# A mixture-of-experts tail with 71 instead of 72 tiles, and partner gathers issued ahead of scatters

## The chip, the cores and the metric

The kernel runs on one core of one Trainium2 chip. The metric is device time in microseconds (us); the time given for a kernel is the median of its runs. The engines are PE (matmul), VectorE (DVE), ScalarE (ACT), GpSimd (POOL) and SyncE (SP), each with a queue of its own that it works off in order; they hand work to each other with semaphores. DMAs are issued by SP, by ScalarE and, where they gather or scatter by a list of row numbers, by GpSimd.

## What is computed

Attention over 256 tokens of each of 16 batches, then a router that chooses two of eight experts for each of the 4096 tokens, a shared expert, and a residual. The change lies in the sum over the experts:

```python
logits = x @ router_w
top_val, top_idx = jax.lax.top_k(logits, K)                      # K = 2 of E = 8
probs = zeros.at[arange(T)[:, None], top_idx].set(sigmoid(top_val))
xin = probs.T[:, :, None] * x[None]
gu = jnp.einsum('etd,edf->etf', xin, gate_up_w)                  # d = 512, f = 2 * 256
gate, up = jnp.split(gu, 2, axis=-1)
h = silu(gate) * up
expert_out = jnp.einsum('eti,eid->etd', h, down_w)
combined = shared + expert_out.sum(axis=0)                       # and x + combined is returned
```

## The kernel before

The program has three blocks, one after the other. The first is the attention of 16 batches; beside it SP clears a table of expert rows in DRAM, a sixteenth in each batch (`clear_rows`). The second is the shared expert; beside it VectorE sorts the tokens by expert, and GpSimd scatters what belongs to each slot (row, weight, partner, output row) to a table in DRAM, which is loaded into `slot_info`. It also leaves, for each token, its hidden row and the sum of shared expert and residual side by side in `rows_ext`.

The third block, the expert block, works on tiles of 128 slots. Every expert's slots are filled up to whole tiles, so 2 x 4096 rows and 8 experts take a number of tiles that depends on the data; `NT` is the number for which the program is written, and tiles beyond those in use are padding, whose slots name row 0 and no partner and no output row (`NOWHERE`, which the bounds check of the DMA leaves out).

Each token has two slots. For the slot that comes first in the order of tiles, its expert's result plus the shared part is stored to `expert_rows`. For the one that comes second, the stored row of the first (its partner) is fetched and added, and the sum is scattered to the output. So a partner lies in an earlier tile or earlier in the order; tile 0 has none.

The work on tile n is spread over the engines:

- GpSimd gathers 128 rows of 4 KB of `rows_ext` into `rows_in` (line 1353, six buffers, three tiles ahead), the partner rows into `partner_rows` (line 1364, two buffers) and scatters `rows_final` (line 1371, two buffers). Its steps are written out by hand in lines 1381 to 1387.
- VectorE scales the rows (1397), multiplies gate and up to `act_h` (`combine`, 1405), copies the turned h (1413), adds the shared part for the store (`add_rest`, 1421) and adds the partner rows (`add_partner`, 1429). Its step n, lines 1435 to 1445, runs add_rest of tile n-2, copy_h of n-1, add_partner of n-2, combine of n, scale_rows of n+2, in this order.
- ScalarE copies the turned rows (1453) and takes the silu (1460), once for each tile.
- SP stores `rows_out` to `expert_rows` (1476).
- PE runs gate-up (1506, eight matmuls), with the turning of h of the tile before (1515, two) in its middle, then turns the next rows (1494, four), then down of the tile before (1525, four).

The partner gather of tile n waits until the rows of tile n-1 are stored (`stored`), and until the addition of tile n-2 has freed its buffer (`final_ready`). The scatter of tile n waits for the addition of tile n. The addition waits for its partner rows and for the scatter of tile n-2. Loops over tiles on ScalarE, SP and PE go through `tiles` (1328): four steps written out, a loop, and the last steps written out.

Of the kernel before, what the change touches and what calls it, by code (L numbers as in the profile page):

```python
# [29 lines left out]
F32 = mybir.dt.float32  # L30
# [3 lines left out]
P = 128  # L34
# [54 lines left out]
def build(nc, x, cond, wq, wo, router_w, gate_up_w, down_w, sh_gate_w, sh_up_w, sh_down_w, out):  # L89
    B, D, T = x.shape  # L90
    E, _, F2 = gate_up_w.shape
    I = F2 // 2
    KD = D // P
# [3 lines left out]
    TOKENS = B * D  # L97
# [5 lines left out]
    with ctx:  # L103
        def sb(name, shape, dt=F32):
            return ctx.enter_context(nc.sbuf_tensor(name, shape, dt))

        def sem(name):
            return ctx.enter_context(nc.semaphore(name))
# [1 line left out]
        bank = [ctx.enter_context(nc.psum_tensor(f"bank{i}", [P, BANK], F32)) for i in range(8)]  # L110
        rows_ext = nc.dram_tensor("rows_ext_dram", [TOKENS, 2, T], F32)

        NT = -(-(2 * TOKENS + E * (P - 1)) // (4 * P)) * 4
        expert_rows = nc.dram_tensor("expert_rows_dram", [NT * P, T], F32)
        hidT_dram = nc.dram_tensor("hidT_dram", [B, P, KT, D], F32)

        ident = sb("ident", [P, P])
# [117 lines left out]
        def exists(kind, g, du):  # L235

            return not (kind == PENULT and g + du > 3) and not (kind == LAST and g + du > 1)
# [27 lines left out]
        def _(sp):  # L265
# [11 lines left out]

            def clear_rows(b):

                n = NT * P // B  # L280
                r = -(-n // P) + 1
                while n % r:
                    r = r + 1
                dst = expert_rows[bass.ds(b * n, n), :].rearrange("(p r) t -> p r t", r=r)
                sp.dma_start(dst, zero_rows[0:n // r, :].unsqueeze(1).broadcast_to([n // r, r, T]))\
                    .then_inc(rows_cleared, 16)
# [86 lines left out]
            def body(b, kind, par):  # L373
                for g in range(G):
                    if g == 0 and exists(kind, 1, 3):
                        load_x(b + 2, par)
                    if g == 0 and kind == LAST:
                        sp.wait_ge(qm_ready, UNITS)
                        for dst, src in zip(shared_raw, (sh_gate_w, sh_up_w, sh_down_w)):
                            sp.dma_start(dst, src.rearrange("(k p) i -> p k i", p=P)).then_inc(shared_loaded, 16)  # L380
                    if exists(kind, g, 2):
                        load_stacks(*place(b, par, g, 2))
                        load_mask_row(*place(b, par, g, 2))
                    if g == 1 and kind != FIRST:
                        store_hidden(b - 1, [(name, misc_count(b, kind, name)) for name in ("prev_hid0", "prev_hid1")])
                    if exists(kind, g, 3):
                        store_split(*place(b, par, g, 3), 0)
                    if exists(kind, g, 1):
                        name = f"max{1 - g}"
                        load_max(*place(b, par, g, 1)[1:], name, misc_count(b, kind, name))  # L390
                    if exists(kind, g, 3):
                        store_split(*place(b, par, g, 3), 1)
                    if g == 1 and kind != FIRST:
                        store_turned(b - 1, [(name, misc_count(b, kind, name)) for name in ("prev_hidT0", "prev_hidT1")])
                    if g == 0:
                        clear_rows(b)
# [10 lines left out]
        def _(pool):  # L407
# [48 lines left out]
            def body(b, kind, par):  # L456
                for g in range(G):
                    for k in range(1, NQ):
                        if k == 2 and exists(kind, g, 3):
                            b3, _, g3 = place(b, par, g, 3)  # L460
                            lower(b3, g3)
                        for pair in range(2):
                            add_probs(b, g, k, pair)
# [411 lines left out]
        experts_loaded = sem("experts_loaded")  # L875
        slot_info = sb("slot_info", [P, NT, 4], I32)
        tile_expert = sb("tile_expert", [1, NT], I32)
        slot_table = nc.dram_tensor("slot_table_dram", [P * NT, 4], I32)

# [3 lines left out]
        with shared:  # L883
            def rb(name, shape, dt=F32):
                return shared.enter_context(nc.sbuf_tensor(name, shape, dt))
# [6 lines left out]

            assert TOKENS < NOWHERE and NT * P < NOWHERE
            expert_no = rb("expert_no", [P, TT, E])
# [395 lines left out]
        with experts:  # L1290
# [3 lines left out]
            def esem(name):  # L1294
                return experts.enter_context(nc.semaphore(name))
# [28 lines left out]
            stored = [esem(f"stored{i}") for i in range(2)]  # L1324
            final_scattered = [esem(f"final_scattered{i}") for i in range(2)]
            block3 = experts.enter_context(nc.Block())

            def tiles(eng, step):

                for n in range(4):  # L1330
                    step(n, n % 2)
                with eng.Fori(2, NT // 2 - 1) as n:
                    for i in range(2):
                        step(2 * n + i, i)
                for n in range(NT - 2, NT + 3):
                    step(n, n % 2)

            def first(n, m=2):
# [9 lines left out]
            @block3.gpsimd  # L1348
            def _(pool):
                def gather(n):  # L1350
                    if n >= DEPTH:
                        pool.wait_ge(out_ready, n - DEPTH + 1)
                    nc.gpsimd.indirect_dma_start(rows_in[n % DEPTH][:, :, :].rearrange("p a t -> p (a t)"), None,  # L1353
                                                 rows_ext.rearrange("r a t -> r (a t)"),
                                                 bass.IndirectOffsetOnAxis(ap=slot_info[:, n, ROW:ROW + 1], axis=0))\
                        .then_inc(gathered[n % DEPTH], 16)

                def gather_partners(n):

                    if n >= 1:  # L1360
                        pool.wait_ge(stored[(n - 1) % 2], 16 * ((n - 1) // 2 + 1))
                    if n >= 2:
                        pool.wait_ge(final_ready, n - 1)  # L1363
                    nc.gpsimd.indirect_dma_start(partner_rows[n % 2][:, :], None, expert_rows[:, :],  # L1364
                                                 bass.IndirectOffsetOnAxis(ap=slot_info[:, n, PARTNER:PARTNER + 1], axis=0),
                                                 bounds_check=NT * P - 1, oob_is_err=False)\
                        .then_inc(partner_gathered[n % 2], 16)

                def scatter(n):
                    pool.wait_ge(final_ready, n + 1)  # L1370
                    nc.gpsimd.indirect_dma_start(out_rows, bass.IndirectOffsetOnAxis(ap=slot_info[:, n, OUT:OUT + 1], axis=0),  # L1371
                                                 rows_final[n % 2][:, :], None,
                                                 bounds_check=TOKENS - 1, oob_is_err=False)\
                        .then_inc(final_scattered[n % 2], 16)

                for n in range(AHEAD):
                    gather(n)
                for n in range(2):
                    nc.gpsimd.memset(partner_rows[n][:, :], 0.0).then_inc(partner_cleared, 1)
                pool.wait_ge(partner_cleared, 2)  # L1380
                for n in range(NT + 2):
                    if n + AHEAD < NT:
                        gather(n + AHEAD)
                    if 0 <= n - 2:
                        scatter(n - 2)
                    if 0 <= n - 1 < NT:
                        gather_partners(n - 1)
                for i in range(2):
                    pool.wait_ge(final_scattered[i], 8 * NT)

            @block3.vector
            def _(dve):
# [77 lines left out]
            @block3.sync  # L1470
            def _(sp):
                def step(n, i):
                    if exists(n - 2):
                        sp.wait_ge(out_ready, n - 1)
                        sp.sem_inc(sp_waits_passed, 1)
                        sp.dma_start(expert_rows[bass.ds((n - 2) * P, P), :], rows_out[i % 2][:, :])\
                            .then_inc(stored[i % 2], 16)
                tiles(sp, step)
                for i in range(2):
                    sp.wait_ge(stored[i], 8 * NT)  # L1480

            @block3.tensor
            def _(pe):
# [45 lines left out]
                def step(n, i):  # L1529
# [6 lines left out]
                    if exists(n - 1):  # L1536
                        down(n - 1, i - 1, expert(n - 1))
                turn_in(0, 0)
                tiles(pe, step)


# [21 lines left out]
```

## Time and profile before

| | us |
|---|---|
| median of 3 runs | 1279.27 |
| lowest and highest of the runs | 1278.2, 1279.38 |
| span of the profiled execution | 1278.2 |
| first and last silu of the expert block | 834.80, 1260.01 |

The profile was taken in one execution. Its span, from the first to the last instruction, is 1278.2 us, to a tenth the lowest of the three times. Engine busy times over the span are 1192.3 us for PE, 696.6 for VectorE, 782.2 for GpSimd and 491.7 for ScalarE. The expert block takes about the last 457 us, from the first gather at 822.1 on. Times in the rows below are counted from the span's start; "idle before <- X" says that the engine stood idle and what ended it.

### The profile page before, as it was taken

To read this page: it belongs to the slowest core of one execution; us is meant where nothing else is said; L and a number is where in the kernel's file an instruction comes from. 1 tells how busy PE (TensorE), PEld (TensorE's weight loads), DVE (VectorE), ACT (ScalarE), POOL (GpSimd) and SP (SyncE) were. 2 spreads that over 40 slices of the span, in tenths; PEclk is the share of its full clock that TensorE was granted. 3 is DMA by queue.
4 is the path that set the end of the run, shared out by engine and by line. 5 is a ranking of instruction groups with operands and counts; after the bars stand their busy time and mean duration, and the time that the engine had idled before them with its cause. 6 is when DMAs were issued, how large, how long until landed. Compare 5 with 4: busy or idle time off the path is not lost. (4 is left out here: it accounts for less than half of the span.)

```text
span 1278.2 us, 20836 instructions
## 1 busy us (share of the span) xinstructions
PE 1192.3 (93%) x5372; PEld 648.1 (51%) x5373; DVE 696.6 (55%) x1243; ACT 491.7 (38%) x922; POOL 782.2 (61%) x526
## 2 busy tenths in 40 slices
PE   4999999999999999999977999699999999999995
PEld 2444545455444555455437999544444444444442
DVE  4776676776766766667615744234444443343333
ACT  1465665665565656556543222011111111111110
POOL 1487877877877877778860277435545445444443
PEclk8799999999999999999988999899999999999998
DMA  6467667677676676685515995534454555556551
GB/s 185 137 169 210 187 171 205 175 183 205 175 195 184 171 200 190 169 215 151 151 69 199 365 359 180 170 102 139 144 162 157 174 177 173 186 184 198 190 201 50
DMA packets 116747, 230.26 MB, mean 180 GB/s; under 512 B 19230, under 2 KB 22046, under 8 KB 116704
## 3 DMA queue, kind: packets, MB, share of 16 engines
q1 hardware_dynamic: 85216, 160.35, 42.6%
q0 software_dynamic: 23936, 54.72, 14.1%
q10 hardware_dynamic: 7552, 14.68, 3.6%
q8 instruction: 19, 0.31, 0.1%
q14 instruction: 24, 0.20, 0.1%
HBM read 150.14 MB, written 98.39 MB: 194 GB/s over the span
## 5 line engine op out<-in xcount | busy, mean ns | idle before, releaser
L762 DVE TENSOR_REDUCE row_max<-bank 128x1 f32<-128x512 f32 x512 | 343.4, 684 | 177.4 <-PE bank L582 176.6
L695 ACT ACTIVATE probsT<-bank 128x512 f32<-128x512 f32 x512 | 300.1, 596 | 227.6 <-PE bank L594 225.5
L451 POOL TENSOR_TENSOR key_sum<-key_sum,probsT 128x1024 f32<-128x1024 f32 x128 | 299.5, 2367 | 0.4 <-ACT probsT L695 0.4
L582 PE MATMUL bank<-k_stack,q_stack 96*128 96x512 f32 x512 | 282.3, 555 | 12.8 <-DMA q_stack<-q_hi 8.1
L1506 PE MATMUL bank<-gate_up_sb,rows_T 128*128 x576 | 273.0, 597 | 1.6 <-ACT rows_T L1453 1.6
L447 POOL TENSOR_TENSOR key_sum<-probsT 128x1024 f32<-128x1024 f32 x64 | 151.3, 2377 | 129.1 <-ACT probsT L695 129.1
L594 PE MATMUL bank<-q_stack,k_stack 99*128 99x512 f32 x512 | 207.4, 406 | 1.7 <-ACT probsT L695 1.5
L1371 POOL DMA_INDIRECT out<-rows_final,slot_info x72 | 73.4, 1020 | 187.4 <-DVE rows_final L1429 185.2
L582 PEld LDWEIGHTS bank<-k_stack,q_stack 96*128 96x128 f32 x512 | 98.5, 193 | 168.4 <-DVE row_max L762 126.4
L1460 ACT ACTIVATE gated<-bank 128x256 f32<-128x256 f32 x72 | 27.6, 383 | 360.4 <-PE bank L1506 360.4
L1506 PEld LDWEIGHTS bank<-gate_up_sb,rows_T 128*128 128x128 f32 x576 | 104.5, 192 | 106.3 <-issue 106.3
L1429 DVE TENSOR_TENSOR rows_final<-bank,partner_rows 128x512 f32<-128x512 f32 x72 | 49.7, 691 | 183.7 <-DMA partner_rows<-expert_rows_dram,slot_info 183.7
L1525 PE MATMUL bank<-down_sb,act_hT 128*128 x288 | 135.6, 593 | 0.6 <-DVE act_hT L1413 0.6
L604 PE MATMUL bank<-probsT,vals 128*32 128x512 f32 x1024 | 135.6, 602 | 0.1
L594 PEld LDWEIGHTS bank<-q_stack,k_stack 99*128 99x128 f32 x512 | 98.0, 191 | 41.3 <-ACT probsT L695 21.4
L1034 POOL DMA_INDIRECT slot_table_dram<-info,table_row x64 | 63.7, 996 | 70.0 <-DVE info L1221 50.7
L1353 POOL DMA_INDIRECT rows_in<-rows_ext_dram,slot_info x72 | 69.6, 966 | 33.9 <-issue 21.4
L1364 POOL DMA_INDIRECT partner_rows<-expert_rows_dram,slot_info x72 | 74.1, 1029 | 25.2 <-issue 25.2
L1043 PE MATMUL bank<-tok_hi,shared_in_hi 128*128 128x256 f32 x256 | 72.5, 283 | 8.3 <-DVE tok_lo L1234 8.3
L497 PE MATMUL bank<-x_row,wqT 128*128 128x512 f32 x128 | 68.8, 625 | 6.2 <-ACT vals L657 5.6
L1043 PE MATMUL bank<-tok_lo,shared_in_hi 128*128 128x256 f32 x256 | 72.3, 282 | 0.0
L1043 PE MATMUL bank<-tok_hi,shared_in_lo 128*128 128x256 f32 x256 | 72.1, 282 | 0.0
(139 smaller groups left out, 1365.3 us busy)
## 6 DMA issues: line engine op xcount, KB each, us to landing
expert_rows_dram<-zero_rows SPq DMA_DIRECT2D x16, 1152.0 KB, 7.2
expert_rows_dram<-rows_out SPq DMA_DIRECT2D x72, 256.0 KB, 2.3
k_stack<-hi_dram SPq DMA_DIRECT2D x60, 256.0 KB, 6.6
q_stack<-hi_dram SPq DMA_DIRECT2D x60, 256.0 KB, 7.1
x_row<-in_x SPq DMA_DIRECT2D x16, 512.0 KB, 3.8
rows_ext_dram<-hid SPq DMA_DIRECT2D x16, 512.0 KB, 5.7
hidT_dram<-hidT SPq DMA_DIRECT2D x16, 512.0 KB, 3.0
tok<-hidT_dram SPq DMA_DIRECT2D x16, 512.0 KB, 5.7
```

The lines of the kernel that those rows point to most:

```text
L447: nc.gpsimd.tensor_tensor(total, probs(0), probs(1), ALU.add).then_inc(added, 1)
L451: nc.gpsimd.tensor_tensor(total, total, probs(k), ALU.add).then_inc(added, 1)
L582: nc.tensor.matmul(logit_bank[i % 2][:, :], q_stack[par][g][0:K_LOGIT, h, q * P:(q + 1) * P], k_stack[par][g][0:K_LOGIT, h, :], start=True ...
L594: nc.tensor.matmul(key_bank[j % 2][:, :], k_stack[par][g][0:K_ALL, h, k * P:(k + 1) * P], q_stack[par][g][0:K_ALL, h, :], start=True, stop ...
L604: last = nc.tensor.matmul(ctx_bank[g][h * DK:(h + 1) * DK, :], vals[g][:, k, h, :], probsT[:, HPU * k + h, :], start=(k == 0), stop=(k == ...
L695: nc.scalar.activation(probsT[:, j, :], key_bank[j % 2][:, :], ACT.Exp, scale=SCALE).then_inc(probs_ready, 1)
L762: nc.vector.tensor_reduce(row_max[g][:, i:i + 1], logit_bank[i % 2][:, :], AX.X, ALU.max)\
L1043: last = nc.tensor.matmul(dst, a, b, start=(start and n == 0), stop=(stop and n == len(pairs) - 1))
L1364: nc.gpsimd.indirect_dma_start(partner_rows[n % 2][:, :], None, expert_rows[:, :], bass.IndirectOffsetOnAxis(ap=slot_info[:, n, PARTNER:PA ...
L1371: nc.gpsimd.indirect_dma_start(out_rows, bass.IndirectOffsetOnAxis(ap=slot_info[:, n, OUT:OUT + 1], axis=0), rows_final[n % 2][:, :], None ...
L1506: last = nc.tensor.matmul(gu_bank[i % 2][:, :], rows_T[i % 2][:, k, :], w, start=(k == 0), stop=(k == KT - 1))
L1525: last = nc.tensor.matmul(out_bank[i % 2][:, :], act_hT[i % 2][:, k, :], w, start=(k == 0), stop=(k == KI - 1))
```

## The change

The number of tiles becomes the largest that the data can need, (2 x 4096 + 8 x 127) // 128 = 71, where before it was rounded up to a multiple of four, 72. The cleared table keeps 72 tiles' rows (`CLEARED`), so that it still divides by 16 batches. The loop over tiles and the closing waits take an odd number of tiles. In GpSimd's step the gather of partner rows of tile n-1 is issued ahead of the scatter of tile n-2.

```diff
-        NT = -(-(2 * TOKENS + E * (P - 1)) // (4 * P)) * 4
-        expert_rows = nc.dram_tensor("expert_rows_dram", [NT * P, T], F32)
+        NT = (2 * TOKENS + E * (P - 1)) // P
+        CLEARED = -(-NT // 8) * 8 * P
+        expert_rows = nc.dram_tensor("expert_rows_dram", [CLEARED, T], F32)
...
-                n = NT * P // B
+                n = CLEARED // B
...
-                with eng.Fori(2, NT // 2 - 1) as n:
+                last = (NT - 2) // 2
+                with eng.Fori(2, last) as n:
                     for i in range(2):
                         step(2 * n + i, i)
-                for n in range(NT - 2, NT + 3):
+                for n in range(2 * last, NT + 3):
                     step(n, n % 2)
...
                 for n in range(NT + 2):
                     if n + AHEAD < NT:
                         gather(n + AHEAD)
+                    if 0 <= n - 1 < NT:
+                        gather_partners(n - 1)
                     if 0 <= n - 2:
                         scatter(n - 2)
-                    if 0 <= n - 1 < NT:
-                        gather_partners(n - 1)
                 for i in range(2):
-                    pool.wait_ge(final_scattered[i], 8 * NT)
+                    pool.wait_ge(final_scattered[i], 16 * ((NT + 1 - i) // 2))
...
-                    sp.wait_ge(stored[i], 8 * NT)
+                    sp.wait_ge(stored[i], 16 * ((NT + 1 - i) // 2))
```

## Rows read from the trace of the kernel before

**Rows 1.** The page's busy tenths in 40 slices of the span, PE.
```profile
PE   4999999999999999999977999699999999999995
```

**Rows 2.** Timeline of ScalarE (start, us, ...): the silu of tiles 1, 38, 69, 71.
```profile
839.93 0.38 ACT L1460 ACTIVATE gated<-bank 128x256 f32<-128x256 f32 x1 [4.10 <-PE bank L1506]
...
1054.98 0.38 ACT L1460 ACTIVATE gated<-bank 128x256 f32<-128x256 f32 x1 [4.85 <-PE bank L1506]
...
1248.39 0.38 ACT L1460 ACTIVATE gated<-bank 128x256 f32<-128x256 f32 x1 [5.39 <-PE bank L1506]
...
1260.01 0.38 ACT L1460 ACTIVATE gated<-bank 128x256 f32<-128x256 f32 x1 [4.78 <-PE bank L1506]
```

**Rows 3.** Stretches: length, busy PE, PEld, DVE, ACT, POOL, PE clock, DMA, GB/s.
```profile
839.93:1054.98 215.05, 215.05 (x669) 105.19 (x668) 93.95 (x184) 35.85 (x74) 107.12 (x107) 1.00 0.48 152
1054.98:1248.39 193.41, 186.09 (x559) 85.62 (x558) 72.67 (x155) 30.00 (x63) 93.38 (x94) 1.00 0.58 188
```

**Rows 4.** Waits (total, times, longest): first from 860 to 1050, then 1058 to 1247.
```profile
DVE rows_final L1429 <- DMA partner_rows<-expert_rows_dram,slot_info: 45.2, 32, 2.1
...
DVE rows_final L1429 <- DMA partner_rows<-expert_rows_dram,slot_info: 121.2, 31, 4.3
...
PEld bank L1515 <- DVE act_h L1405: 15.4, 16, 1.2
```

**Rows 5.** Chain that ended last (start, us, what): at tile 33, at tile 65.
```profile
1034.95 3.08 DMA partner_rows<-expert_rows_dram,slot_info
...
1038.05 0.70 DVE rows_final L1429
...
1039.58 1.01 POOL out L1371
...
1040.90 3.21 DMA partner_rows<-expert_rows_dram,slot_info
...
1238.63 0.70 DVE rows_final L1429
...
1241.47 3.62 DMA partner_rows<-expert_rows_dram,slot_info
```

**Rows 6.** Timeline of GpSimd at tile 36's partner gather, of VectorE at tile 66.
```profile
1054.64 1.03 POOL L1364 DMA_INDIRECT partner_rows<-expert_rows_dram,slot_info  x1 [1.97 <-issue]
...
1239.96 0.68 DVE L1421 TENSOR_TENSOR rows_out<-bank,rows_in 128x512 f32<-128x512 f32 x1
```

**Rows 7.** Timeline around the silu of tile 29, several engines.
```profile
1002.62 0.38 ACT L1460 ACTIVATE gated<-bank 128x256 f32<-128x256 f32 x1 [4.78 <-PE bank L1506]
1002.85 1.88 PE L1525 MATMUL bank<-down_sb,act_hT 128*128 x4
...
1004.77 0.69 DVE L1421 TENSOR_TENSOR rows_out<-bank,rows_in 128x512 f32<-128x512 f32 x1 [0.22 <-PE bank L1525]
1005.71 0.33 SPq L1476 DMA_DIRECT2D expert_rows_dram<-rows_out  x1
...
1006.71 0.42 DVE L1413 COPY act_hT<-bank 128x256 f32<-128x256 f32 x1 [1.24 <-PE bank L1515]
```

**Rows 8.** Issue to landing: L1476 from 850 on; 1200 to 1248; L1364 from 1247.
```profile
DMA to landing us min/median/max: 2.0/2.4/3.0
...
DMA to landing us min/median/max: 2.6/2.7/2.8
...
DMA to landing us min/median/max: 2.1/2.1/2.3
```

**Rows 9.** Timeline of GpSimd at tile 0's partner gather, and that gather's landing.
```profile
828.13 0.94 POOL L1353 DMA_INDIRECT rows_in<-rows_ext_dram,slot_info  x1 [0.30 <-issue]
829.38 1.03 POOL L1364 DMA_INDIRECT partner_rows<-expert_rows_dram,slot_info  x1 [0.30 <-issue]
...
DMA to landing us min/median/max: 4.9/4.9/4.9
```

**Rows 10.** Timeline of GpSimd: the last scatter.
```profile
1273.36 1.02 POOL L1371 DMA_INDIRECT out<-rows_final,slot_info  x1 [2.66 <-DVE rows_final L1429]
```

## Prediction

> **What bounds the kernel now.** The slices of the page come first: from slice 27 on (about 830 us) PE is shown busy at nine tenths or more [rows 1]. This is the expert block, the only part whose loop the change touches. A full busy share is no proof, since matmul records overlap, so the second view is the start of the silu, one per tile. From tile 1 to tile 38 it goes from 839.93 to 1054.98, 37 steps of 5.812 us. From tile 38 to tile 69 it goes from 1054.98 to 1248.39, 31 steps of 6.239 us. The last two steps, to 1260.01, are 5.81 each again [rows 2]. So there are two regimes.
>
> In the first, PE has no idle time at all (215.05 busy of 215.05) at a granted clock of 1.00 [rows 3]: eight gate-up matmuls, four down matmuls and six transposes set 5.812 us, and I take that as the floor of a tile. In the second, PE shows 7.3 us of idle time [rows 3] and the turning of h waits for act_h on VectorE [rows 4]. VectorE in turn stands 121.2 us before the addition of partners, until the partner rows land; in the first regime that was 45.2 us, and PE did not feel it [rows 4].
>
> The chain of waits says why the partner rows are late. It is a ring: partner gather 3.6 us from issue to landing, addition 0.70, about 0.83 until GpSimd has taken up the released scatter, scatter issue 1.01, a gap of 0.30, the next partner gather [rows 5]. That is 3.62 + 0.70 + 0.83 + 1.01 + 0.30 = 6.46 us a tile late in the block. Earlier the landing is 3.08 and the ring 5.95 (from gather to gather, 1034.95 to 1040.90, [rows 5]), just above the floor: the wait before the addition grows slowly, to 2.1 us at the longest [rows 4], and a single GpSimd gap of 1.97 us ahead of the gather of tile 36 uses up what was left [rows 6]. After that every tile pays the ring.
>
> **The change, part by part.** *The order in GpSimd's step.* Now a step is gather of expert rows, scatter of tile n-2, partner gather of tile n-1; after the change the last two swap. What is removed is the edge from the addition of tile n-2, by way of its scatter, to the partner gather of tile n-1. The partner gather keeps two waits of its own: that the output rows of tile n-2 are stored, and that the addition of tile n-3 is done. Moved behind it on GpSimd's queue are one scatter (1.01 us plus 0.30) and, in the next step, the gather of expert rows (about as long to issue as the other two, 1.0 plus 0.30). A wait for the store now holds up these two, where before it was long satisfied. Who waits for them: the scatter's landing frees rows_final only two tiles later, and the expert rows are scaled two tiles after their gather.
>
> When is the gather issued then? Counted from a tile's silu in the first regime [rows 7]: down begins at +0.23 and lasts 1.88, the store's addition runs from +2.15 to +2.84, SP issues the store at +3.09. The store lands 2.0 to 3.0 us after issue, late in the block 2.7 [rows 8], so mostly at +5.1 to +5.9; with 0.83 to take up a released wait, the partner gather goes out at +5.9 to +6.7. Its rows land 3.1 to 3.6 us later [rows 5], at +9.0 to +10.3. VectorE reaches the addition, behind its copy of h, at about +10.2 (the silu period of 5.81 plus the 4.5 us from silu to the end of the copy, [rows 7]). So the wait before the addition almost disappears, and even the 2.1 us of [rows 4] did PE no harm.
>
> What loops remain? Through the scatter, now over two tiles: landing 3.62, addition 0.70, take-up 0.83, scatter 1.31, expert gather 1.3: 7.8 us, or 3.9 a tile. Through the store, over two tiles: from the start of one addition of partners to the end of the next store's addition 2.01 (1238.63 to 1240.64, [rows 5, 6]), SP 0.25 [rows 7], store 2.7 [rows 8], take-up 0.83, partner gather 3.62: 9.4 us, or 4.7 a tile. GpSimd alone: three issues and three gaps, 3.9 a tile. All are below 5.812, so PE is late next, and all tiles run at its floor. The saving is 193.41 - 31 x 5.812 = 13.2 us. The cover of this estimate is 11.62 - 9.4 = 2.2 us: as long as store and partner gather together are not later by more than that, their delay is free.
>
> That sum rests on the unknown landing time of a gather in its new place. From below nothing is gained (PE is the floor). From above: on the one occasion when a partner gather went out 1.25 us behind a gather of expert rows, at tile 0, which can have no partner yet, it landed after 4.9 us [rows 9]; gathers that fetch nothing otherwise take 2.1 [rows 8]. So a place directly behind costs 2.8 us. With GpSimd waiting for the store, though, the gather of expert rows is out 5.81 - 1.33 - 1.31 = 3.2 us earlier, 1.9 us more than at tile 0, which leaves 0.9 of the 2.8. I take 0.9 as the upper bound, inside the cover of 2.2.
>
> Here a rule of the Trainium skill speaks against the change. Its page "DMA: Bandwidth & Descriptors", section "Queues, rings and completion order", says that on each DMA engine descriptors of a ring are consumed in order, and that a semaphore increment lands only after every earlier write of that engine. By it a small partner gather right behind the 4 KB expert rows lands no sooner than these; the tile-0 row agrees. What it would make of the time if the distance were not kept is the first rival.
>
> *71 tiles instead of 72.* One step of PE goes: 5.8 us. The tile left out is padding: the last five partner gathers land in 2.1 to 2.3 us [rows 8], against 3.6 just before [rows 5], so they fetch next to nothing. The cleared table keeps 72 tiles' rows, so the clearing DMAs of the attention part stay. The constants and the slot table are smaller by one tile, on short operations; nothing is counted for that.
>
> *The end of the block.* Now the time from the last silu (1260.01) to the end of the span is 18.2 us, three passes through the ring. After: partner gather of the last tile at +6.1 (store landing 2.2), landing 2.1 later with no rows, addition 0.70 and take-up 0.83, so the last scatter starts at about +9.8. From the start of the last scatter to the end of the span 4.84 us pass now (1273.36 to 1278.20, [rows 10]): +14.6. Saving 3.6 us; with the store at 2.0 it is 3.8, and with a GpSimd gap of 1.97 as in [rows 6] in the path it is 1.6.
>
> **The sum.** 839.93 + 69 x 5.812 = 1240.96 for the last silu, plus 14.6: a span of 1255.6 us. Against the profiled 1278.2 that is 22.6 less (13.2 + 5.8 + 3.6). The profiled execution's span is the same as the lowest of the three timed runs to a tenth, 1.1 below their median; taking the difference from the median gives 1279.27 - 22.6 = 1256.6 us.
>
> **The rivals.** *The queue takes the ring's place.* GpSimd falls behind, the expert gather stands directly ahead of every partner gather, and 2.8 us are added. The store loop is then 9.4 + 2.8 = 12.2, 6.1 a tile, in the late stretch: of the 13.2 only 31 x 0.14 = 4.3 are saved, and the end gives back 2.8. 1279.3 - 4.3 - 5.8 - 0.8 = 1268.4 us. For it: the tile-0 row. Against: GpSimd has some 1.9 us to spare in each step. 8 in 100.
>
> *The order does nothing.* Partner gathers still go out late, because the store, not the scatter, really ends the wait. Then only the tile is saved: 1273.5 us. For it: the wait is in the program. Against: the chain goes through the scatter, and the gather follows its issue by a bare 0.30 us (1039.58 + 1.01 to 1040.90, [rows 5]); the store it also needs has landed by +5.9, while the addition ahead of the scatter starts only after the copy of h (+4.5, [rows 7]) and its wait (45.2 / 32 = 1.4, [rows 4]), so that the gather goes out at about 4.5 + 1.4 + 0.70 + 0.83 + 1.31 = +8.7. 5 in 100.
>
> *Slower.* The store loop becomes the bound above today's mean. The place is GpSimd's wait for the store, now ahead of scatter and expert gather; the price is the 2.8 of the queue plus a store stretched because it meets the expert gather, which now goes out at nearly the same time. It decides from a loop of 12.3 us for two tiles (twice the 6.14 that gives today's end). With stores at 3.0, the longest of [rows 8], and partner gathers at 6.5 in every tile: 2.01 + 0.25 + 3.0 + 0.83 + 6.5 = 12.6, 6.3 a tile, 839.93 + 69 x 6.3 + 17.4 = a span of 1292 us. 4 in 100: both prices would have to stand in all tiles, and 3.0 is rare.
>
> **How the numbers follow.** The forecast has the remaining 83 in 100, and 1256.6 us. Its own range runs from 1254 (shorter end, run-to-run 0.6) to 1261 (a GpSimd gap in the end, and a few tiles with a late gather before the new phase settles). The 8-in-10 range is 1253 to 1264: the bound of 0.9 us in the new place costs nothing by the sum, and 1264 takes in a late stretch that still pays half of its excess (1256.6 + 6.6 = 1263). What a measurement here can tell from no change is 0.2%, 2.6 us; all cases but the last are faster by more. Faster 0.94, same 0.02, slower 0.04.
>
> **What would show it.** Silu steps of 5.81 from tile 1 to tile 70; a wait of VectorE before the addition of partners of well under 1 us on average instead of 2.6; the partner gather released by the store of rows_out, about 3 us after SP's issue; no wait of PE for act_h; the last silu near 1241 and about 14.6 us behind it. It is wrong if late tiles still step above 5.9, if partner gathers land after 5 us or more, or if the end keeps its 18 us.

## The result, and the profile after

| | before | after |
|---|---|---|
| median, us | 1279.33 | 1257.91 |
| range of the runs | 1278.2 to 1279.71 | 1256.34 to 1258.96 |
| ratio, 95% interval | | 0.9823 (0.9807 to 0.984) |
| span of the profiled execution | 1278.2 | 1256.4 (its time: 1258.96) |
| first silu to end of span | 443.40 | 421.84 |
| silu of tile 38 to that of tile 69 | 193.41 | 180.03 |
| last silu to end of span | 18.19 | 15.82 |

Spans are given to a tenth, so the figures to the end of the span are good to 0.05 us.

The kernel became 1.8% faster: 1257.9 us where 1256.6 was predicted. Lines of the expert block stand two lower in the changed file: the silu is L1462, gate-up L1508, down L1527, the turning of h L1517, the store L1478, the gather of expert rows L1355, the partner gather L1366, the scatter L1373, the addition of partners L1431.

The chain that ended last, by engine and by the first lines (page of the kernel after):

```profile
PE 33%; DMA 1%; issue 0%; POOL 0%; ACT 0%; DVE 0%; POOLq 0%; SPq 0%
```

The chain ran through partner gather, addition and scatter [rows 5]; now it is PE's own work through the whole expert block. The silu of tiles 1, 38 and 70 (timeline of ScalarE: start, duration, ...) and the two stretches (columns as in rows 3), to be laid beside [rows 2, 3]:

```profile
839.69 0.38 ACT L1462 ACTIVATE gated<-bank 128x256 f32<-128x256 f32 x1 [4.10 <-PE bank L1508]
...
1054.74 0.38 ACT L1462 ACTIVATE gated<-bank 128x256 f32<-128x256 f32 x1 [4.86 <-PE bank L1508]
...
1240.58 0.38 ACT L1462 ACTIVATE gated<-bank 128x256 f32<-128x256 f32 x1 [4.78 <-PE bank L1508]
...
839.69:1054.74 215.05, 215.05 (x669) 105.28 (x668) 96.70 (x185) 35.85 (x74) 108.63 (x108) 1.00 0.49 153
1054.74:1240.58 185.84, 185.84 (x576) 90.92 (x575) 83.64 (x159) 31.02 (x64) 93.82 (x94) 1.00 0.61 195
```

From tile 38 to tile 70, 185.84 us are 32 steps of 5.81, and PE is busy in all of them; before, 31 steps took 193.41. The waits from 1058 to 1230 (total, times, longest), of which [rows 4] shows those before:

```profile
POOL partner_rows L1366 <- DMA expert_rows_dram<-rows_out: 47.9, 21, 3.3
...
DVE act_h L1407 <- ACT gated L1462: 34.5, 30, 1.2
...
POOL partner_rows L1366 <- DVE rows_final L1431: 18.8, 9, 2.2
```

VectorE's wait for partner rows is gone from the list, and so is PE's wait for act_h. VectorE now waits for the silu, that is, for PE. GpSimd's wait has moved from the scatter to the partner gather. The addition that the third line names had ended some 6.6 us before each of these gathers went out, while the store had landed 0.78 us before each, so there too it is the store that came last. One tile in the first regime, as in [rows 7] (several engines):

```profile
1002.37 0.38 ACT L1462 ACTIVATE gated<-bank 128x256 f32<-128x256 f32 x1 [4.78 <-PE bank L1508]
...
1004.53 0.69 DVE L1423 TENSOR_TENSOR rows_out<-bank,rows_in 128x512 f32<-128x512 f32 x1 [0.83 <-PE bank L1527]
...
1008.34 1.02 POOL L1366 DMA_INDIRECT partner_rows<-expert_rows_dram,slot_info  x1 [2.26 <-DMA expert_rows_dram<-rows_out]
1009.67 1.03 POOL L1373 DMA_INDIRECT out<-rows_final,slot_info  x1 [0.31 <-issue]
...
1011.00 0.97 POOL L1355 DMA_INDIRECT rows_in<-rows_ext_dram,slot_info  x1 [0.30 <-issue]
...
1012.62 0.68 DVE L1431 TENSOR_TENSOR rows_final<-bank,partner_rows 128x512 f32<-128x512 f32 x1
```

The partner gather goes out 5.97 us after the silu and the addition starts 10.25 after it, with no idle time noted ahead of it. The landing times (issue to landing, from 1055 to 1200) of partner gather, gather of expert rows and store:

```profile
DMA to landing us min/median/max: 2.6/3.2/3.9
...
DMA to landing us min/median/max: 4.5/4.8/5.2
...
DMA to landing us min/median/max: 2.0/2.1/2.3
```

In the same stretch before, these medians were 3.3, 4.5 and 2.6 us.

### The profile page after: what moved, and what is told of

It is laid out like the page before. It is cut to its first block and busy times, and to the rows that moved or that the text cites. A ratio compares the mean times of both kernels' runs of the same rounds, so it can differ in the third digit from the quotient of the medians.

```text
span 1256.4 us, 20742 instructions
## 1 busy us (share of the span) xinstructions
PE 1181.8 (94%) x5354; PEld 648.7 (52%) x5355; DVE 705.2 (56%) x1238; ACT 490.7 (39%) x920; POOL 779.5 (62%) x523
## 5 line engine op out<-in xcount | busy, mean ns | idle before, releaser
L1508 PE MATMUL bank<-gate_up_sb,rows_T 128*128 x568 | 269.5, 597 | 1.6 <-ACT rows_T L1455 1.6
L1366 POOL DMA_INDIRECT partner_rows<-expert_rows_dram,slot_info x71 | 72.4, 1020 | 170.3 <-DMA expert_rows_dram<-rows_out 88.3
L1462 ACT ACTIVATE gated<-bank 128x256 f32<-128x256 f32 x71 | 27.2, 384 | 342.4 <-PE bank L1508 342.4
L1508 PEld LDWEIGHTS bank<-gate_up_sb,rows_T 128*128 128x128 f32 x568 | 103.2, 192 | 105.0 <-issue 105.0
L1527 PE MATMUL bank<-down_sb,act_hT 128*128 x284 | 133.7, 593 | 1.0 <-DVE act_hT L1415 1.0
L1355 POOL DMA_INDIRECT rows_in<-rows_ext_dram,slot_info x71 | 69.0, 971 | 33.5 <-issue 16.4
L1373 POOL DMA_INDIRECT out<-rows_final,slot_info x71 | 73.0, 1027 | 24.4 <-issue 23.1
L1423 DVE TENSOR_TENSOR rows_out<-bank,rows_in 128x512 f32<-128x512 f32 x71 | 49.1, 691 | 57.9 <-PE bank L1527 57.9
L1415 DVE COPY act_hT<-bank 128x256 f32<-128x256 f32 x71 | 30.1, 424 | 87.9 <-PE bank L1517 87.9
L1407 DVE TENSOR_TENSOR act_h<-gated,bank 128x256 f32<-128x256 f32 x71 | 29.9, 421 | 87.3 <-ACT gated L1462 87.3
```

The source lines that it names most:

```text
L1508: last = nc.tensor.matmul(gu_bank[i % 2][:, :], rows_T[i % 2][:, k, :], w, start=(k == 0), stop=(k == KT - 1))
L1527: last = nc.tensor.matmul(out_bank[i % 2][:, :], act_hT[i % 2][:, k, :], w, start=(k == 0), stop=(k == KI - 1))
```

## The experiments

The span includes 830 us ahead of the expert block, in which executions differ by up to 4 us without any change there. So beside the time each run is read by the stretch from the first silu to the end of its span (the block), and by its silu steps.

### The two parts alone

The swap alone, on 72 tiles:

```diff
                     if n + AHEAD < NT:
                         gather(n + AHEAD)
+                    if 0 <= n - 1 < NT:
+                        gather_partners(n - 1)
                     if 0 <= n - 2:
                         scatter(n - 2)
-                    if 0 <= n - 1 < NT:
-                        gather_partners(n - 1)
```

> 72 tiles as before, only the order of partner gather and scatter swapped. Theory (the ring through the scatter is gone, PE's 5.81 us a tile is the bound, the end is shorter): 1279.3 - 13.2 for the late stretch - 2.4 to 4.5 for the end = 1261.6 to 1263.7 us, silu steps of 5.81 throughout. Rival, the order does nothing and the gain came from the tile: 1279 us. Rival, the queue takes the ring's place: late steps of 6.1 us and about 1274 us.

Measured: 1262.75 us beside 1280.0 for the kernel before in the same session, ratio 0.987 (0.9854 to 0.9887): 17.25 us less by the medians, 16.6 by the ratio. Block 426.02, all steps 5.81, end 14.2 us.

71 tiles alone, from the changed kernel:

```diff
-                    if 0 <= n - 1 < NT:
-                        gather_partners(n - 1)
                     if 0 <= n - 2:
                         scatter(n - 2)
+                    if 0 <= n - 1 < NT:
+                        gather_partners(n - 1)
```

> 71 tiles, partner gather behind the scatter as before. Theory: one PE step of 5.8 us goes and nothing else, 1273.5 us; late silu steps stay at 6.2 us and the end at about 18 us. Rival, the tile taken away lies in the cover of something else: 1279 us. Rival, the two parts act only together (the tile count frees something that the order needs): less than 4 us here and less than 17 in the run of the swap alone.

Measured: 1275.81 us beside 1280.0, ratio 0.9965 (0.9953 to 0.9978): 4.2 us less by the medians, 4.5 by the ratio. Block 439.36, 4.0 less. Steps of tiles 38 to 60 are 6.18 (6.16 before), those from 60 to 67 6.47 (6.42). The end is 19.45 us, 1.3 longer than before, and a GpSimd gap of 2.2 us falls in it (the gap at the end, below). A step of 5.8, less that 1.3 and less 0.5 for the slower steps, is the 4.0 of the block.

What follows: the parts add up. The blocks are shorter by 17.4 and 4.0, together 21.4, and by 21.6 with both. The order carries four fifths of the gain, and the tile is worth one step of PE.

### How late may the partner gather be?

First, 1.7 us later:

```diff
                     if n >= 2:
                         pool.wait_ge(final_ready, n - 1)
+                    pool.wait_ge(in_copied, min(n + 3, NT))
                     nc.gpsimd.indirect_dma_start(partner_rows[n % 2][:, :], ...
```

> The changed kernel, but each partner gather also waits until ScalarE has copied in the rows of two tiles later, which puts it about 1.7 us later (at +7.7 after the tile's silu instead of +6.0). Theory (a cover of some 2 us): VectorE waits for the partner rows by 0.5 to 1.5 us a tile, PE feels nothing, steps stay 5.81 and the time 1258 us. Rival, there is no slack and the release of the partner gather is on the path: 0.85 us a tile (1.7 over two tiles), some 1315 us.

Measured: 1258.53 us, ratio 0.9833 (0.9816 to 0.985); block 421.88, steps 5.81. Waits from 1058 to 1230:

```profile
POOL partner_rows L1367 <- ACT rows_T L1456: 60.7, 28, 2.2
...
DVE rows_final L1432 <- DMA partner_rows<-expert_rows_dram,slot_info: 30.9, 29, 2.3
```

VectorE waits 1.07 us a tile for the partner rows again, and PE does not feel it. The partner gather now goes out 1.2 us ahead of the store, which lands after 3.1 us instead of 2.1 (medians from 1055 to 1200), and that is covered as well. The cover is real at this size.

Then far later, in a loop of one tile:

```diff
+                    pool.wait_ge(h_copied, min(n + 2, NT))
                     nc.gpsimd.indirect_dma_start(partner_rows[n % 2][:, :], ...
```

> The changed kernel, but each partner gather also waits until VectorE has copied the next tile's turned h, which puts it some 4.5 us later and makes a loop of one tile again: take-up 0.83, landing 2.7 early and 3.3 or more late, addition 0.70, act_h 0.41, turn 0.5, copy of h 0.42 and small gaps: 5.8 early, 6.3 to 6.8 late. Theory (a one-tile loop through the partner gather's landing is what cost the time before): steps of 5.81 until the loop passes that, 6.3 or more late, 1272 to 1290 us, PE waiting for act_h again. Rival, the landing of partner rows never was the cause: steps of 5.81 and 1258 us.

Measured: 1288.09 us beside 1278.61, ratio 1.0063 (1.004 to 1.0087), slower than the kernel before. Steps 5.93, 6.16, 6.45 and 6.62 (tiles 1 to 20, 20 to 38, 38 to 60, 60 to 67). Waits from 1058 to 1247:

```profile
DVE rows_final L1432 <- DMA partner_rows<-expert_rows_dram,slot_info: 120.1, 29, 4.7
POOL partner_rows L1367 <- DVE act_hT L1416: 84.1, 30, 3.4
...
PEld bank L1518 <- DVE act_h L1408: 17.0, 14, 1.5
```

These are the waits of [rows 4] again, 120.1 us against 121.2. The landing of partner rows inside a one-tile loop is enough to bring back the whole loss, and more.

### The price of the place in the queue

GpSimd waits for the store ahead of the gather of expert rows too, so this gather goes out 1.3 us ahead of each partner gather:

```diff
+                    if 2 <= n <= NT:
+                        pool.wait_ge(stored[n % 2], 16 * ((n - 2) // 2 + 1))
                     if n + AHEAD < NT:
                         gather(n + AHEAD)
                     if 0 <= n - 1 < NT:
                         gather_partners(n - 1)
```

> The changed kernel, but GpSimd waits for the stored rows ahead of the gather of expert rows too, so that this gather goes out directly ahead (1.3 us) of each partner gather. It prices the place in the queue. Rival of the prediction (each partner gather lands 2.8 us later, 5.5 to 6.1 us after issue): the store loop is 2.01 + 0.25 + 2.1 + 0.83 + 1.27 + 5.5 to 6.1 = 12.0 to 12.6 us for two tiles, 6.0 to 6.3 a tile, 1271 to 1290 us. If the partner gather only waits until the gather ahead has landed (4.8 us after its issue, 3.5 after the partner's) and then moves its own rows, it lands after 4.5 to 5.0 us, the loop is 11.0 to 11.5 and still hidden: 1258 us. If the place in the queue costs nothing: landing 2.7 to 3.3 and 1258 us.

Measured: 1274.04 us beside 1280.0, ratio 0.9947 (0.9927 to 0.9968); block 435.79. Steps stay 5.81 to tile 38 and are 6.22 and 6.43 after it. Landing times of the partner gather and of the store from 1055 to 1200:

```profile
DMA to landing us min/median/max: 4.2/4.6/5.1
...
DMA to landing us min/median/max: 3.5/4.0/4.5
```

The place costs the partner gather 1.4 us (4.6 instead of 3.2), which alone would have stayed hidden, as the middle expectation said. But the store went from 2.1 to 4.0 as well. Gather of expert rows, partner gather and store in this kernel, and then partner gather, gather of expert rows and store in the changed one (timeline of GpSimd and SP):

```profile
1099.86 0.97 POOL L1355 DMA_INDIRECT rows_in<-rows_ext_dram,slot_info  x1 [2.31 <-DMA expert_rows_dram<-rows_out]
1101.14 1.02 POOL L1366 DMA_INDIRECT partner_rows<-expert_rows_dram,slot_info  x1 [0.30 <-issue]
...
1102.12 0.33 SPq L1480 DMA_DIRECT2D expert_rows_dram<-rows_out  x1
```

```profile
1101.39 1.02 POOL L1366 DMA_INDIRECT partner_rows<-expert_rows_dram,slot_info  x1 [2.35 <-DMA expert_rows_dram<-rows_out]
...
1104.05 0.97 POOL L1355 DMA_INDIRECT rows_in<-rows_ext_dram,slot_info  x1 [0.30 <-DVE rows_out L1423]
...
1104.23 0.33 SPq L1478 DMA_DIRECT2D expert_rows_dram<-rows_out  x1
```

Here the store is issued 2.3 us after the gather of expert rows and 1.0 after the partner gather, while both are on their way (in other tiles 1.7 to 2.6 and 0.4 to 1.3). In the changed kernel it is issued 0.2 us after the first and 2.8 after the second, and neither stretches it. From the landing of the store to the gather that waits for it 0.26 us pass in this kernel, not 0.83. The loop is then 2.01 + 0.25 + 4.0 + 0.26 + 1.27 + 4.6 = 12.39 us for two tiles, 6.2 a tile, which is the 6.22 seen to tile 60. So my middle expectation had the gather right and the time wrong, since it took the store for constant. This is the mechanism of the slower rival, met in a kernel that keeps the swap: of the 21.4 us gained, 6 were left.

### What comes after PE

Part of the matmuls is left out, so that PE's floor falls by an estimated 2.57 us a tile. Gate-up:

```diff
-                    for k in range(KT):
-                        if k == KT // 2 and exists(n - 1):
+                    for k in range(2):
+                        if k == 1 and exists(n - 1):
                             turn_h(n - 1, i - 1)
```

and down in the same way with one of its two steps. With the swap:

> The changed kernel with two of the four contraction steps of gate-up and one of the two of down left out (the output is then not the reference's), which takes 2.6 us off PE's floor of a tile: 5.81 - 2.57 = 3.24 us. It lays bare what comes after PE. Theory: the two-tile loop through the store, 2.01 + 0.25 + 2.0 + 0.83 + 2.7 to 3.3 = 7.8 to 8.4, and GpSimd's three issues: 3.9 to 4.6 us a tile, 1135 to 1180 us. Rival, another loop stands just under 5.81: steps above 5 us and over 1200 us.

with 71 tiles and the old order:

> The same parts of gate-up and down left out (the output is not the reference's), 71 tiles, but scatter ahead of partner gather as before. Theory, the ring through the scatter is a limit of its own: 5.8 to 6.5 us a tile although PE needs 3.2, 1265 to 1280 us, almost that of the full work. Rival, the ring was only PE's wait seen from another side: steps as in the kernel with the swap, 1135 to 1180 us.

Measured, one execution each: 1195.38 us with the swap (block 361.45) and 1258.50 without (block 423.72). Steps with the swap: 4.43, 4.82, 5.24, 5.52 in the four ranges of tiles named above; without: 5.02, 5.76, 6.26, 6.31. The old order is a limit of its own: late in the block it takes as long with half of PE's work as with all of it (6.26 against 6.18). PE's granted clock was 0.90 on average there (from 1050 to 1150: 2.4 GHz for most of the time, 1.2 in short stretches, with PE often idle; 1.00 in the kernel before). But PE was busy for only 69 of these 100 us, so the clock does not explain the steps, and the chain that ended last hardly touches PE (page of this run):

```profile
DMA 17%; issue 7%; POOL 6%; DVE 4%; PE 1%; POOLq 0%; ACT 0%
```

For the new order the chain names the loop (start, us, what):

```profile
1098.62 4.02 DMA partner_rows<-expert_rows_dram,slot_info
...
1103.27 0.41 DVE act_h L1407
1103.68 0.40 DVE rows_scaled L1399
1104.08 0.61 DVE rows_out L1423
...
1104.92 3.95 DMA expert_rows_dram<-rows_out
...
1109.65 3.91 DMA partner_rows<-expert_rows_dram,slot_info
```

It is the two-tile loop through the store, link by link as the prediction wrote it: from partner gather to partner gather 11.03 us, 5.5 a tile. Its links on the engines are as long as estimated. The DMAs are not: the store takes 3.95 instead of 2.0 to 2.7 and the partner gather 3.9 instead of 3.3. That is why the steps missed the 3.9 to 4.6 expected. The store now goes out about 1.0 us behind a partner gather, where it is 3.0 in the changed kernel (medians from 1055 to 1150); whether this or the faster pace as such stretches the DMAs was not separated.

### The gap at the end

The end was 1.2 us longer than predicted. The chain there (kernel after: start, us, what):

```profile
1242.30 0.70 DVE rows_out L1423
...
1243.08 2.00 DMA expert_rows_dram<-rows_out
...
1245.14 2.73 issue
...
1248.07 1.03 POOL partner_rows L1366
```

The store lands at 1245.08, and the partner gather could go out 0.8 us later. It goes out 3.0 later: GpSimd stands 2.73 us for nothing that the profile shows, where 0.56 is usual in the chain of the kernel before. The same gap of about 2 us stood in both kernels ahead of the 114th GpSimd DMA of the block and ahead of the 211th, which before is the partner gather of tile 69 (1.85 us idle instead of 0.30) and here that of tile 70, the last (both lines from the kernel after):

```profile
1051.92 1.03 POOL L1373 DMA_INDIRECT out<-rows_final,slot_info  x1 [1.96 <-issue]
...
1248.07 1.03 POOL L1366 DMA_INDIRECT partner_rows<-expert_rows_dram,slot_info  x1 [5.22 <-issue]
```

With 72 tiles and the swap the 211th is the scatter of tile 68, off the last path, and there the end was 14.2 us with the last partner gather 5.3 us after the last silu (14.6 and 6.1 were reckoned). Four runs tried to move the gap. 48 instructions more on GpSimd in the block before:

```diff
+                for _ in range(48):
+                    pool.sem_inc(pool_waits_passed, 1)
                 pool.wait_ge(pads_stored, 16)
```

> The changed kernel with 48 semaphore increments more on GpSimd, in the block before, where it waits tens of us for the slot descriptions. In the changed kernel GpSimd stands about 2 us after 113 and after 210 of its DMAs in the expert block, the second time ahead of the last partner gather. Theory, the gap comes by the count of its instructions: both gaps move about 18 DMAs (6 tiles) ahead, the last partner gather goes out about 5.4 us after the last silu instead of 7.5, the end is 13.7 instead of 15.8 us, 1255.8 us. Rival, the gap comes by the count of DMAs: it stays where it is, 1257.9 us.

Measured: 1258.03 us, ratio 0.9835 (0.9811 to 0.9858); block 421.91, both gaps where they were. One DMA less, the partner gather of tile 0:

```diff
-                    if 0 <= n - 1 < NT:
+                    if 1 <= n - 1 < NT:
                         gather_partners(n - 1)
```

(the addition of tile 0 doesn't wait then, and those of the other even tiles wait for 16 less).

> The changed kernel without the partner gather of tile 0, which can have no partner (its partner rows stay the zeros they are cleared to). The 2 us gap of GpSimd stood ahead of its 211th DMA of the expert block in the kernels before and after alike. Theory, it comes by the count of these DMAs: it moves from the last partner gather to the scatter after it, the last partner gather goes out 5.4 us after the last silu instead of 7.5, the end is 14.6 instead of 15.8 us, 1256.7 us. Rival, the gap belongs to the time or the place in the program: the end stays 15.8.

Measured: 1257.50 us, ratio 0.983 (0.9817 to 0.9844); block 421.88, end 15.86. The 114th DMA is now a gather of expert rows and starts 1.06 us after the one ahead instead of 0.30; the second gap stayed at the last partner gather, now the 210th. One DMA more, tile 0's partner gather twice:

```diff
                     if 0 <= n - 1 < NT:
                         gather_partners(n - 1)
+                    if n == 1:
+                        pool.wait_ge(partner_gathered[0], 16)
+                        gather_partners(0)
```

(the additions of the even tiles then wait for 16 more).

> The changed kernel with tile 0's partner gather (which fetches nothing) issued twice. Theory, the gap comes by the count of DMAs: it moves one DMA ahead, to the scatter of tile 68, off the path of the last tile, the end is 13.7 to 14.2 us as in the run with 72 tiles and the swap, 1256 us. Rival: the end stays 15.8, 1257.9 us.

Measured: 1259.30 us, ratio 0.9832 (0.9818 to 0.9845); block 421.85, end 15.82. Here the first gap moved from the scatter of tile 35 to the partner gather of tile 36, which is the 114th DMA in this kernel, but the second stayed at the last partner gather again, now the 212th. Ten instructions more in the block itself:

```diff
+                for _ in range(10):
+                    pool.sem_inc(pool_waits_passed, 1)
                 for n in range(NT + 2):
```

> The changed kernel with ten semaphore increments more on GpSimd ahead of its steps in the expert block. With one DMA more or less in tile 0 GpSimd's first gap of 2 us stayed at its 114th DMA, the second at the last partner gather; 48 increments in the block before moved neither. Theory, the gaps come by the count of GpSimd's instructions since the start of the expert block (97 DMAs are some 260 of them): ten more put both gaps three or four DMAs earlier, to the 110th or 111th and off the last tile's path, the last partner gather goes out 5.3 us after the last silu, the end is 13.7 instead of 15.8 us, about 1256 us. Rival, by the count of DMAs or by the place: the gaps stay at the 114th DMA and at the last partner gather, end 15.8 us, 1257.9 us.

Measured: 1258.00 us, ratio 0.9827 (0.9814 to 0.984); block 421.86, both gaps unmoved. (The trace records 199 instructions of GpSimd from the 114th of its DMAs to the 211th, not 260, so ten more are worth some five DMAs.) The run with the gather ahead says the same on a larger scale: GpSimd has one wait more in each tile there, 259 recorded instructions instead of 223 from the block's first gather to its 114th DMA, and the gap, 1.26 us in that run, stands ahead of the 114th again. So the first gap follows the count of DMAs since the start of the block and neither the tile nor the instructions; the last one follows none of the counts tried. What makes it is open, and no version came out ahead of the changed kernel.

### Did the gap of tile 36 start the late regime?

The kernel before, with 24 small gathers ahead in the block before (4 KB each by the code, not 4 KB in all):

```diff
                 pool.wait_ge(pads_stored, 16)
+                for r in range(24):
+                    nc.gpsimd.indirect_dma_start(spare[:, r, :], None, router_w[:, :], ...)
+                pool.wait_ge(spare_loaded, 24 * 16)
```

> The kernel before, with 24 small gathers of 4 KB in all to an unused tile issued by GpSimd in the block before, where it waits 50 us for the slot descriptions. If all DMAs of GpSimd count, the gap that stood ahead of the partner gather of tile 36 comes ahead of that of tile 28. Theory of the prediction (a single gap uses up the slack of the ring): silu steps leave 5.81 from about tile 30 instead of 38, by 0.1 us a tile at first, and the time changes by less than 2 us. Rival, the ring passes the floor by its own length: steps stay 5.81 to about tile 36 wherever the gap is. If DMAs of the earlier block don't count: the gap stays at tile 36.

Measured: 1287.94 us beside 1279.48, ratio 1.0061 (1.0043 to 1.008). The gap stayed ahead of the 114th DMA of the block, tile 36, and the steps left 5.81 at tile 38 as before. These DMAs of the earlier block don't count, so the question was not put. The 8 us more lie ahead of the block (first silu at 842.43 instead of 834.80): the slot scatters began 9 us later. My expectation of under 2 us had overlooked these.

Two traces answer part of it. In the kernel before, the addition of partners waits 2.3 us at tile 35 and 4.3 at tile 36, behind the gap (timeline of VectorE):

```profile
1050.13 0.69 DVE L1429 TENSOR_TENSOR rows_final<-bank,partner_rows 128x512 f32<-128x512 f32 x1 [2.33 <-DMA partner_rows<-expert_rows_dram,slot_info]
...
1057.95 0.69 DVE L1429 TENSOR_TENSOR rows_final<-bank,partner_rows 128x512 f32<-128x512 f32 x1 [4.34 <-DMA partner_rows<-expert_rows_dram,slot_info]
```

So the gap used up the slack at once. But it does not keep the late regime up: in the old order with half of PE's work, where PE does not set the pace, the ring's own steps grow from 5.76 (tiles 20 to 38) to 6.26 us (38 to 60), past PE's 5.81. The ring would have come to bind without the gap; how many tiles later, no run shows.

## Why the prediction was right, point by point

- **PE's floor.** Right. 5.812 us was forecast for every tile; it is 5.81 to the end, and the last silu came at 1240.58 against 1240.96.
- **The ring, 13.2 us.** Right: 193.41 - 180.03 = 13.4. The swap alone shortens the block by 17.4 with the end included, and the old order without half of PE's work still takes 6.26 us a tile.
- **When the gather goes out.** Right: +5.97 where +5.9 to +6.7 was reckoned, and the addition at +10.25 where it was +10.2. Stores landed sooner than taken (2.1 instead of 2.7). Before, a store went out 0.7 us behind a scatter and 0.6 ahead of a partner gather; now it goes out 1.4 to 1.7 us behind the scatter and some 3 behind the partner gather. Which of the two counted was not tried alone.
- **The loops that remain and their cover.** The loop was right; its length is not one number. With the medians measured after the change (store 2.1, take-up 0.78, partner gather 3.2) the prediction's sum gives 8.3 us for two tiles at PE's pace, not 9.4; when the loop itself sets the pace, its DMAs stretch it to 11.0, only 0.6 below PE's 11.62. So 2.2 us is no fixed cover: delays change the DMA times too. A delay of 1.7 a tile at the gather was free although the store then took 3.1 us; how much more would have been was not tried.
- **The queue.** The bound of 2.8 directly behind the gather of expert rows was too high, 1.4 by measurement (tile 0's gather, from which it was taken, stood behind five gathers of expert rows issued within 6 us, the last of which landed after 5.9 us), and the kept distance made it vanish: late in the block the landing is 3.2 us, no longer than before. The Trainium skill's rule (page "DMA: Bandwidth & Descriptors", section "Queues, rings and completion order", that an increment lands only after the earlier writes of its engine) stands there in a paragraph on the queues of SP and ScalarE, while these gathers go out from GpSimd. The run in which the gather stood directly ahead agrees with it: there the partner gather landed 1.27 + 4.6 = 5.9 us after that gather's issue, which itself landed after 4.5.
- **One tile, 5.8 us.** Right as a step. Alone it shows as 4.0 in the block, the rest going into a longer end (1.3) and slower steps (0.5).
- **The end, 3.6 us.** This term was mis-sized: 18.19 - 15.82 = 2.4. The last store landed sooner than reckoned (+4.5 against +5.3), and the gap then held the partner gather to +7.5 against +6.1. The prediction priced such a gap at 1.97 and left it out of the sum. The 18.2 us before hold a gap as well, which the prediction does not mention: the 1.85 us, instead of 0.30, ahead of tile 69's partner gather held up the last passes through the ring. With the gap off the last path, on 72 tiles, the end is 14.2, near the 14.6 forecast.
- **The sum.** 13.4 + 5.8 + 2.4 = 21.6 us by the trace, against 13.2 + 5.8 + 3.6 = 22.6 forecast. The prediction set the span of the profiled execution beside the lowest time as if the two were one measure; in the later runs the time lies 1.7 to 2.6 us above the span of the same execution. That drops out of a difference of spans.
- **The rivals.** That the order does nothing fell with the swap alone. That the queue takes the ring's place, and the slower rival, did not come about here, but the run with the gather directly ahead shows their mechanism at 6.2 to 6.4 us a tile, with the store as the larger part of the price (1.9 of 3.3 us). The stretched stores there go out 0.4 to 2.6 us behind the two gathers; a gather of expert rows issued 0.1 to 0.4 us before it, of which the slower rival was afraid, does it no harm.
- **What stays open.** How long the ring would have stayed under PE's floor without the gap at tile 36, and what makes GpSimd's gaps.

## What to carry to other kernels

A queue that issues in order ties together what has nothing to do with each other: here the gather of the next tile waited behind the scatter of the last, which waited for the gather before. Write such loops down with their length in tiles; a loop of one tile must be below the floor of the bound engine, a loop over two may be twice as long. When a loop is found hidden, take its DMAs from a run in which it binds, since transfers that fitted at the old pace can stretch at a faster one, and two whose bytes move at the same time can pay for each other.

## What the runs showed of the hardware

- A store of 256 KB lands after 2.1 us when a 512 KB gather is issued 0.1 to 0.4 us before it (changed kernel), after 3.1 when the partner gather is 1.2 us ahead and that gather 4.3 (the partner gather 1.7 us later), and after 4.0 when they are 0.4 to 1.3 and 1.7 to 2.6 us ahead (the gather directly ahead). The issue on GpSimd alone takes 1 us, and the gather's bytes then move behind the store's. The DMA records of the changed kernel show it for the gather issued at 1104.05 and the store issued at 1104.23: from 1104.9 to 1105.95 SP's queue moves 0.26 MB and GpSimd's next to nothing, and from there to 1108.4 GpSimd's moves 0.52 MB.
- GpSimd stands 1.96 or 1.97 us ahead of its 114th gather or scatter of the block in eleven of the fourteen kernels traced, in 71 and 72 tiles alike and in blocks of 361 to 453 us. In the other three it shows less plainly: 1.26 and 1.06 us idle, and 3.2 from release to issue instead of 0.8. The Trainium skill's page "Runtime: NRT & Kernel Launch", section "Instruction fetch mechanics", says that an engine's instructions are refilled in blocks of 256. By that a gap made by a refill would come sooner by ten instructions, some five DMAs at two recorded instructions each, with ten more ahead of it; it did not move, so the runs don't bear this out as its cause.
- Executions differ by up to 4 us ahead of the expert block (first silu at 831.7 to 835.7 where that part is unchanged) and by 0.1 us in the block from kernel to kernel that keep the changed kernel's pace (421.84 to 421.91 in six, with spans read to a tenth). Such a stretch tells far smaller differences apart than the time does.
